# GpSimd weaves all ten pieces of the placing operands in a row, and adds the early rows afterwards

## The diff under test

Additions 3 to 7 of the lists stood between the pieces that GpSimd weaves, one after every second piece. Now the ten pieces are woven first. Additions 3 and 4 follow them, ahead of the reads of the loop's first two tiles, and additions 5, 6 and 7 come after these reads, ahead of the early tiles' additions. The first hunk only writes two calls as a loop.

```diff
                 for u in range(4, NA):
                     read_early(u)
-                add_rows(1)
-                add_rows(2)
+                for u in range(1, 3):
+                    add_rows(u)
...
                 for m in range(NCHOICE // UNROLL):
                     weave(m)
-                    if m % 2:
-                        add_rows(3 + m // 2)
+                for u in range(3, 5):
+                    add_rows(u)
...
                 read(0, 0)
                 read(1, 1)
+                for u in range(5, NL):
+                    add_rows(u)
                 for u in range(NA - 1):
                     add_early(u)
                 read(2, 0)
                 add_early(NA - 1)
```

## What the kernel has to compute

```python
# N = 3125 nodes, D = 256, 53125 edges with self loops, all float32
xn = layernorm(x)
x = x + relu(gat(xn, edges)) + linear_attention(xn)
xf = layernorm(x)
gate_logits = xf @ Wg + bg                      # 8 experts
top_w, top_i = top_k(gate_logits, 2); top_w = softmax(top_w)
for e in range(8):
    h = gelu(xf @ W1[e] + b1[e])                # 256 -> 1024
    out += w_dense[:, e:e+1] * (h @ W2[e] + b2[e])
return x + out
```

## The kernel as it stood

| | us |
|---|---|
| device time, median of 3 (1143.09 to 1149.85) | 1143.8 |
| profiled execution: its own time | 1149.13 |
| profiled execution: span | 1147.0 |
| last gather of edges issued | 723.64 |
| GpSimd's first weaving instruction starts | 773.60 |
| VectorE's last `find` starts its mask (line 2436) | 792.17 |
| GpSimd's last weaving instruction ends | 801.41 |
| the tile loop's first transposition (line 1665) | 826.96 |

### One profiled run, no edit

How to read it: one execution, slowest core, us unless ns; L and a number is a source line. 1 busy time by engine, 2 the same in 40 slices (tenths; PEclk the granted TensorE clock), 3 DMA queues, 4 the chain that set the end, 5 groups by cost and what they waited for, 6 DMA issues and landing times.

```text
span 1147.0 us, 18551 instructions
## 1 busy us (share of the span) xinstructions
PE 940.2 (82%) x5243; PEld 833.1 (73%) x5244; DVE 499.4 (44%) x1386; ACT 420.0 (37%) x1120; POOL 563.5 (49%) x580
## 2 busy tenths in 40 slices
PE   7958778665897748782888778997999999999995
PEld 6857666554676636572777667877999999999994
DVE  6664546465547536671544445664111111111110
ACT  5516323223333312440555146543333333333331
POOL 2253666666666656646666546327433333333332
PEclk8977767787767777785888878989999999999998
DMA  7335443434443434443454435368266655556661
GB/s 215 108 107 163 106 122 103 121 105 124 133 117 117 139 102 111 132 145 97 141 177 141 129 103 183 104 210 263 37 181 183 181 171 160 176 181 183 183 183 19
DMA packets 79414, 162.21 MB, mean 141 GB/s; under 512 B 11568, under 2 KB 45252, under 8 KB 79219
## 3 DMA queue, kind: packets, MB, share of 16 engines
q0 software_dynamic: 30528, 69.83, 24.6%
q1 hardware_dynamic: 48259, 91.06, 24.0%
q10 hardware_dynamic: 560, 0.52, 0.1%
HBM read 144.12 MB, written 17.25 MB: 141 GB/s over the span
## 4 chain that ended last, share of the span: by engine, by line
PE 54%; DVE 14%; issue 12%; another core or an unknown queue 9%; DMA 5%; DVEq 2%; POOL 1%; ACT 1%; ACTq 0%; POOLq 0%
PE bank L1529 13%; PE bank L1698 10%; PE bank L1677 9%; PE bank L1424 5%; DMA gathered<-xn_table,one_hot 4%; DVE gathered L1966 4%; DVE acc L1941 3%; PE bank L1505 3%; PE bank L1516 2%; PE bank L1344 2%; DVE one_hot L1921 2%; PE bank L1375 2%; PE bank L1587 1%; PE bank L1449 1%
## 5 line engine op out<-in xcount | busy, mean ns | idle before, releaser
L967 POOL DMA_INDIRECT gathered<-h_table,src_row x416 | 400.7, 963 | 232.5 <-issue 118.2
L1529 PE MATMUL bank<-gathered,one_hot 128*128 128x260 f32 x832 | 279.1, 491 | 119.2 <-DVE acc L1941 91.2
L1529 PEld LDWEIGHTS bank<-gathered,one_hot 128*128 128x128 f32 x832 | 197.1, 247 | 171.2 <-DVE acc L1941 101.6
L1309 ACT ACTIVATE one_hot<-bank,one_hot 128x128 f32<-128x128 f32 x328 | 93.8, 369 | 193.2 <-PE bank L1677 193.2
L1025 POOL DMA_INDIRECT out<-one_hot x41 | 63.9, 1558 | 185.9 <-DVE one_hot L2478 73.6
L1677 PEld LDWEIGHTS bank<-one_hot,acc 128*128 128x128 f32 x1312 | 152.9, 192 | 2.8 <-ACT one_hot L1301 0.8
L1677 PE MATMUL bank<-one_hot,acc 128*128 128x128 f32 x1312 | 153.4, 275 | 0.5 <-ACT one_hot L1301 0.5
L1424 PEld LDWEIGHTS bank<-adc,w_sb 128*128 128x128 f32 x832 | 131.7, 224 | 28.0 <-issue 17.6
L1698 PE MATMUL bank<-w_sb,one_hot 128*128 x656 | 149.3, 381 | 0.0
L1698 PEld LDWEIGHTS bank<-w_sb,one_hot 128*128 128x128 f32 x656 | 121.5, 190 | 16.3 <-issue 0.7
L1424 PE MATMUL bank<-adc,w_sb 128*128 x832 | 116.8, 265 | 20.0 <-issue 20.0
(11 more groups left out here) (354 smaller groups left out, 998.6 us busy)
## 6 DMA issues: line engine op xcount, KB each, us to landing
acc<-in_L_ffn_W SPq DMA_DIRECT2D x42, 1024.0 KB, 6.4
w_sb<-in_L_ffn_W SPq DMA_DIRECT2D x14, 1024.0 KB, 8.1
w_sb<-key_table SPq DMA_DIRECT2D x52, 256.0 KB
gathered<-h_table,src_row POOLq DMA_INDIRECT x416
h_table<-acc SPq DMA_DIRECT2D x25, 130.0 KB, 2.2
xs<-in_L_ffn_W SPq DMA_DIRECT2D x3, 1024.0 KB
out<-xs SPq DMA_DIRECT2D x5, 512.0 KB
xn_table<-w_sb SPq DMA_DIRECT2D x5, 512.0 KB
```

Source lines behind the costliest of these rows:

```text
L967: pool.indirect_dma_start(gathered[:, r, j, :], None, h_table, bass.IndirectOffsetOnAxis(ap=src_row[:, t:t + 1], axis=0)).then_inc(gather_ ...
L1309: op = act.activation(hiddenT[:, k, g * P:(g + 1) * P], hidden_bank[2 * k + half][:, f * P:(f + 1) * P], ACT.Gelu, bias=b1_slot[:, k, g:g ...
L1529: mm = pe.matmul(sum_bank[r % SUMS][:, 0:ROW], one_hot[:, r, j, :], gathered[:, r, j, :], start=(j == 0), stop=(j == G - 1))
```

## Timing with the edit

The kernel now needs 1.0% more time.

The changed kernel takes 1162.1 us, the median of 15 runs, against 1151.1 us of the kernel before, also of 15 runs. The ratio is 1.0102, with a 95% interval from 1.0077 to 1.0127: it is slower by 1%, and the interval leaves open on which side of 1% it lies. The three runs shown at first had a median of 1143.8 us; with twelve more the kernel before stands 7.3 us higher, so the ratio counts, not the distance to 1143.8.

The account below looks back on a forecast made before the run. PE was taken to bound the kernel after the gathers: a stall of some 15 us at the third tile, less the gained 7, leaves it 7 to 9 us later to the end, giving 1152 us, between 1141 and 1160.

Parts of the forecast that it names:

- The gain at the weaving: Placing products on PE: without the 4.87 us stall and with a faster run of products, about 7 us gained.
- The late weights: SyncE's 4 MB go out near 804 us instead of 789; the next additions beside them take 8.5 and 6.2 us.
- strongest way to the other side: Additions land every 4.1 us beside the weights too, third tile's read in by 837, part of 7 us kept: 1138 us.
- The length of the chain: GpSimd, sixth addition to fifth early tile's: seven intervals, 8.5 + 6.2 + 5 x 4.1 = 35 us, read issued near 841.
- The read's landing: Loop's third tile: 5 to 7 us from the read's issue, so its rows are in by 846 to 848.
- The lag: PE stalls some 15 us at the third tile, goes on 7 to 9 us later; lag stays to the end.
- The time: Whole kernel: 1152 us, between 1141 and 1160; chance of slower by over 1% 0.30, within 1% 0.66, faster 0.04.

## Afterwards

### Why the prediction had the mechanism right and its size wrong

The main cause of the loss is a stall of 19.2 us on TensorE at the third tile of the expert loop. In the changed kernel GpSimd issues five additions of early rows only after the weaving; each addition waits for the landing of the one before; and the read of that tile's rows stands behind eight of them in GpSimd's order, counted from the sixth addition. The read was issued 72.4 us behind GpSimd's first weaving instruction, against 57.0 us before the change, and TensorE turned the tile 75.5 us behind it, against 65.2 us before. With the read alone put ahead of four additions the stall at this tile fell to 0.4 us, and one of 16.0 us arose at the next tile, whose read was still behind the additions. With the fourth and fifth list's additions back between the pieces the ratio to the kernel before was 0.9985 (interval 0.9947 to 1.0023) instead of 1.0102. The sixth addition still started 27.6 us behind the first weaving there, against 29.8 in the changed kernel and 15.8 before; but the 4 MB of weights, which SyncE sends when five additions have landed, had gone out 14 us sooner, and the seven intervals up to the addition ahead of the read took 31.1 us instead of 40.7. The loss came from the late start and the weights beside the additions together.

- **The gain at the weaving.** The prediction said that TensorE would go through the placing products without its stall of 4.9 us, for about 7 us in all. That held: they ended 8.4 us earlier. With the five additions left out altogether, the third tile was turned 9.3 us earlier and the kernel took 0.9835 of the time before. The gain was undersized by 1.4 to 2.3 us.
- **The late weights.** The prediction said that SyncE's 4 MB would go out near 804 us of the span instead of 789 and slow the additions beside them; its strongest way to the other side was that they would not be slowed. The first held (the last 2 MB at 805.88 us, intervals of 8.5 and 7.6 us between additions), and with half of the 4 MB left out these two intervals fell to 6.9 and 4.1 us. TensorE itself did not wait for the weights: with three additions left out and the weights as late as in the changed kernel its stall was 6.3 us, and with only the read put ahead 0.4 us. The Trainium skill, DMA: Bandwidth & Descriptors, section Queues, rings and completion order, says that a DMA engine with work on several queue rows takes turns between them packet by packet. By that rule an addition beside large loads gets only a share of each engine; the intervals here, long beside loads and 4.1 us without, agree with it.
- **The length of the chain, where the step failed.** The prediction put the seven intervals from the sixth addition to the one ahead of the read at 35 us: 8.5 and 6.2 us beside the weights and five times 4.1. They took 40.7 us. The second was 7.6 us instead of 6.2. The five that it took at 4.1 us were 4.1, 6.3, 6.0, 4.0 and 4.1: two of them fell beside the loop's own weight loads, which start at 824.00, while before the change those loads began at 832.11, behind the read of the third tile. The whole chain had been moved into another stretch of time, and its steps had been priced from the old one.
- **The read's landing.** The prediction took 5 to 7 us from a read of the loop, where the DMA engines moved 187 GB/s. This read let TensorE go on in 3.1 us, in which they moved 85 GB/s. By luck this miss of 2 to 4 us hid part of the other.
- **The lag.** The prediction had a stall of some 15 us at the third tile, and the kernel going on 7 to 9 us later than before. The stall was 19.2 us. At the third tile the lag was 10.3 us (75.5 - 65.2), at the fourth 12.6 (85.06 - 72.44). The difference between the two is the clock, a term that the sum had left out, that is, put at nothing: after the stall sixteen products took 5.74 us instead of 3.62, at a granted clock of 0.60. The Trainium skill, TensorE: Matmul & The Clock Gate, in its part on the clock gate, has two levels, 1.2 GHz when the engine has been idle and 2.4 GHz when it has been busy; the rows agree, with 1.00 again from 856. The prediction also said that the lag stays to the end, as the loop has TensorE full. At the end of the program it was 11.1 us in the profiles, so it stayed but for 1.5 us.
- **The time.** The prediction added its 8.2 us to a median of three runs, 1143.8 us. Fifteen runs of the same kernel gave 1151.1 us. The measured 1162.1 us lies 10.1 us above the forecast of 1152 and outside the range of 1141 to 1160. Of these 10.1 us, 7.3 are the starting point and 2.8 the effect, which was 11.0 us instead of 8.2; either miss alone would have left the time inside. The three runs had spread from 1143.1 to 1149.9 us, which was a sign that the starting point was uncertain by about as much as the effect is large.

What stays open: without the later additions the expert loop itself ran 3.8 to 5.5 us faster (289.6 us with all five left out and 291.3 us with three left out, from the third tile to the last product, against 295.1 before). Its tiles then followed each other every 7.24 or 7.25 us almost without exception, while in the other kernels some took 7.3 to 8.5 us, in part behind waits of 0.2 to 1.1 us for a read. Why these reads were punctual in two kernels was not tried. It is part of why the kernel without five additions was faster by 1.65%, and no part of the loss of the change: the changed kernel's loop took 296.0 us from the same point, the clock's 2.1 us among them.

### What to carry to other kernels

Before work is moved out of an engine's instruction stream, look what stands behind its new place: an in-order engine that issues reads and chained additions makes every read as late as the chain. Price the steps of a moved chain from the stretch of time that it will fall into, with the transfers of that stretch beside it, not from the one it left. Look also which transfers on other queues wait for the chain: here the weights became late with it and slowed its next steps. An idle time of TensorE costs more than its length, since the products after it run at the lower clock (1.2 to 2.5 us more for sixteen of them here), and a slack that can be seen on one engine (GpSimd idle between additions) is no proof that the order of the additions was free. And a forecast in us stands on the time that it starts from: here a median of three runs was 7.3 us below that of fifteen.

### What the runs showed of the hardware

- A weight load of 2 to 4 MB on SyncE's queue stretched an indirect addition of 128 KB on GpSimd's queue from 4.1 us between issues to 6.9 to 8.5 us. Beside the loop's first loads of 1 MB each the intervals were 4.9 to 7.2 us.
- A read of 128 rows let TensorE go on 3.0 to 3.1 us after its issue while the DMA engines moved 85 to 87 GB/s (changed kernel, half of the weights left out, and the fourth tile with the read put ahead). It took 5.0 us at 223 GB/s (the third tile there), about 7 us in the loop of the kernel before at 187 GB/s, but only 3.5 us at 195 GB/s with additions 3 and 4 put back; so the rate alone does not give the time.
- After 15.5 to 19.2 us of idling, sixteen products that take 3.62 us took 5.6 to 6.1 us; after 7.6 us of idling they took 6.0 us, and after 6.3 us 4.85 us. The penalty did not grow with the idle time.
